# Two local attentions and two gated MLPs in one block, on shared tiles and banks, with each stage's first work placed inside the steps of the stage ahead

### What is the reference?

```python
x = x + _layernorm(_L0_attn_ref(_layernorm(x), ...))
x = x + _layernorm(_L0_ffn_ref(_layernorm(x), ...))     # the change lies in this part
x = x + _layernorm(_L1_attn_ref(_layernorm(x), ...))
x = x + _layernorm(_L1_ffn_ref(_layernorm(x), ...))

def _L0_ffn_ref(x, ...):                                # two layers of this
    h = shift_token(x)                                  # upper 64 channels come from the token before
    q, k, v = jnp.split(h @ wqkv, 3, axis=-1)           # 8 heads of 64
    q, k = rotary_xpos(l2norm(q) * qs, l2norm(k) * ksc)
    x = x + local_attention(q, k, v) @ wo               # windows of 64, softmax, causal
    h = layernorm(shift_token(x)) * lg + lb
    a, g = jnp.split(h @ w1 + b1, 2, axis=-1)           # 341 columns each
    x = x + (a * gelu(g)) @ w2 + b2
```

### What does the change do?

One block holds all four stages. Each stage is now a set of functions for each engine, and a stage is handed the functions of the stage behind it (`m`, `follower`), which it calls at given places. A `Room` holds one set of tiles and four PSUM tensors of two banks each, used by attentions and MLPs alike. The last step of attention is written out for TensorE. For the first pair of an MLP, `measure_first`, `root_first` and `scale_first` normalise it, `turn_first`, `take_first` and `low_first` turn and split it, and `hidden_first`, `gelu_first` and `gate_first` do its first products; `turn_first` and `key_first` of an attention are the transposes and the K product of its first sequence. Bodies that are only moved or indented anew are left out below, as are the tile declarations.

```diff
-def window_attention(nc, n_seq, x, z, w, c, layer, shift, entry, following, leaving_stage, behind):
+def window_attention(nc, ctx, room, n_seq, x, z, w, c, layer, shift, entry, leaving_stage, behind):
...
     # POOL
-                pipeline(pool, n_seq, step, 4, closing=lambda: following.open_pool(pool))
+            if back and back.last:
+                m.root_first()
+            if done and done.last:
+
+                ring_c.wait_filled(pool, "P1", done)
+                m.ones_first()
...
     # DVE, in step
             if back:
                 maxima(0, back)
+            if back and back.last:
+
+                m.measure_first()
+            if done and done.last:
+                m.low_first()
             if done:
                 normalised(1, done)
...
                 maxima(1, back)
                 ring_a.wait_filled(dve, "P0", back)
...
+            if back and back.last:
+                m.scale_first()
+            if done and done.last:
+                m.gate_first()
...
-                pipeline(dve, n_seq, step, 4, closing=lambda: following.open_dve(dve))
...
     # ACT, in step
                 taken("P1", done, pT[:, 1].rearrange("p s i q -> p (s i q)"))
                 y_taken(0, done)
+            if done and done.last:
+                m.take_first()
+                m.gelu_first()
...
     # PE
+        def last_step():
+
+            probs_transposed(1, last)
+            y_transposed(0, last)
+            m.turn_first()
+            m.hidden_first([("g", 0)])
+            attended(1, last)
+            short.wait_free(pe, "out", last)
+            output(last, [0])
+            ring_c.wait_drained(pe, "P1", last)
+            m.hidden_first([("a", 0), ("g", 1)])
+            y_transposed(1, last)
+            m.hidden_first([("a", 1)])
+            output(last, [1]).then_inc(short.filled.sem, 1)
...
-def gated_mlp(nc, n_seq, x, z, w, c, layer, shift, entry, following, next_weights):
+def gated_mlp(nc, ctx, room, n_seq, x, z, w, c, layer, shift, entry, attention, following, next_weights):
...
+    turned = ring("x", [room.bank("a", 0)], ["xnT"])
+    gate_in = ring("g", [room.bank("a", 1), room.bank("c", 1)], gates, gates)
+    linear_in = ring("a", [room.bank("c", 0), room.bank("b", 0), room.bank("b", 1)], linears, linears)
+    summed = ring("o", [room.bank("s", 0), room.bank("s", 1)], ["out"], ["out"])
...
     # POOL
+            attention.residual_added(pool)
+            nc.gpsimd.tensor_copy(shift.h[1][:, :, lower_half], quad(last, z)[:, :, lower_half]).then_inc(kept, 1)
+            entry.rsqrt(pool, "", last)
+            if next_weights:
+                next_weights.set_low(pool, range(0, 3))
+            if follower:
+                follower.low_first()
+            if next_weights:
+                next_weights.set_low(pool, range(3, 6))
+            if last_layer:
+                entry.rsqrt(pool, "y", first)
+                entry.residual(pool, first)
+                following.open_pool(pool)
...
     # DVE
+            copy_upper()
+            dve.wait_ge(kept, 1)
+            wait_apart(nc, dve, c, copied_up, 1, 2)
+            entry.measure_shifted(dve, last)
+            gated(1, first)
+            turned.wait_filled(dve, "xnT", first)
+            entry.scaled(dve, "", last, entry.shifted(last))
+            gated(2, first)
+            if follower:
+                follower.tables()
+            low_half(last)
+            add_out(first)
+            if follower:
+                dve.wait_ge(summed.drained.sem, summed.drained.done("out", first))
+                follower.copy_first()
+            else:
+                wait_apart(nc, dve, c, summed.drained.sem, summed.drained.done("out", first), 3)
+                entry.moments(dve, "y", first, [quad(first, z)[:, t] for t in range(QUAD)])
+            gated(0, last)
+            gated(1, last)
+            if last_layer:
+                entry.scaled(dve, "y", first, [quad(first, z)[:, t] for t in range(QUAD)])
+            gated(2, last)
+            if last_layer:
+                dve.wait_ge(rst.sem, rst.done("x", first))
+                following.open_dve(dve)
+            add_out(last)
+            if follower:
+                follower.keys_measured()
...
     # ACT
+            gelu(1, first)
+            gelu(2, first)
+            if next_weights:
+                next_weights.set_high(act, range(0, 3))
+            take(last)
+            gelu(0, last)
+            if follower:
+                follower.halve_first()
+            if next_weights:
+                next_weights.set_high(act, [3])
+            gelu(1, last)
+            if next_weights:
+                next_weights.set_high(act, [4])
+            gelu(2, last)
+            if next_weights:
+                next_weights.set_high(act, [5])
...
     # PE
+            hidden_products([("g", 2)], first)
+            attention.residual_added(pe)
+            shifted()
+            hidden_products([("a", 2)], first)
+            products([0, 1], first)
+            turn(last)
+            products([2], first).then_inc(summed.filled.sem, 1)
+            hidden_products([("g", 0), ("a", 0)], last)
+            if follower:
+                follower.turn_first()
+            hidden_products([("g", 1), ("a", 1), ("g", 2), ("a", 2)], last)
+            pe.wait_ge(copied_up, 1)
+            products([0, 1], last)
+            if follower:
+                linear_in.wait_drained(pe, "a0", last)
+                gate_in.wait_drained(pe, "g2", last)
+                follower.key_first()
+            products([2], last).then_inc(summed.filled.sem, 1)
+            if follower:
+
+                summed.wait_drained(pe, "out", last)
...
-        for layer in range(LAYERS):
-            window_attention(nc, n_seq, x, z, w, c, layer, shifts[layer], local[layer], gated[layer],
-                             None if layer else tokens, None if layer else c["latent_loaded"].start)
-            gated_mlp(nc, n_seq, x, z, w, c, layer, shifts[layer], gated[layer],
-                      latent if layer == LAYERS - 1 else local[layer + 1],
-                      None if layer else next_weights)
+        with nc.Block() as block:
...
+                w0_pe.set_up()
+                for stage in (w0_pe, m0_pe, w1_pe, m1_pe):
+                    stage.run()
```

More of the change, by code:

```diff
@@ new lines, in window_attention @@
+    qT, kT, probs, pT, inv_den, y, yT = room.qT, room.kT, room.probs, room.pT, room.inv_den, room.y, room.yT
+    h_high, h_low = Count(sem("h_high"), ["h"], ["h"]), Count(sem("h_low"), ["h"], ["h"])
+    ring_a = ring("a", [room.banks["a"]], a_order)
+    ring_b = ring("b", [room.banks["b"]], b_order)
+    ring_c = ring("c", [room.banks["c"]], c_order)
+    short = ring("short", [room.bank("s", i) for i in range(2)], short_order)
+    of = {job: r for r, order in ((ring_a, a_order), (ring_b, b_order), (ring_c, c_order),
+                                  (short, short_order)) for job in order}
@@ new lines, in window_attention, with moves @@
+    turn = Count(sem("turn"), turn_order, [], ["add.Q", "max.0", "max.1", "inv.0"], ["inv.1"])
+    gps = Count(sem("gps"), pool_order)
+    squared = Count(sem("squared"), ["K", "Q"])
+    biased = Count(sem("biased"), ["0", "1"], [], ["0", "1"])
+    setup, tables_done, stored = sem("setup"), sem("tables_done"), sem("stored")
+    moved = [sem(f"moved{u}") for u in range(2)]
+    z_copy, copied = entry.z_copy, entry.copied
+    def moves(seq):
+        return 16 * seq.number + (32 - 16 * seq.parity)
@@ new lines, in per_head, with sided, at, on_pool @@
+    def per_head(a):
+        return a.rearrange("p t (h d) -> p (t h) d", h=NH)
+    def sided(bank, width):
+        wide = bank[:, :].rearrange("p (s e) -> p s e", s=SIDES)[:, :, 0:PAIRS * width]
+        return wide.rearrange("p s (i e) -> p s i e", i=PAIRS)
+    def at(number):
+        return Seq(number, number % 2, n_seq) if 0 <= number < n_seq else None
+    first, last = at(0), at(n_seq - 1)
+    steps = [tuple(at(s - stage) for stage in range(4)) for s in range(n_seq + 3)]
+    def on_pool(pool, m):
+        def sin(kind, seq):
+            if seq.first and kind == "K":
+                pool.wait_ge(tables_done, 4 + 3 * first_layer)
+            if not seq.first:
+                pool.wait_ge(turn.sem, turn.done("add." + kind, seq.before()))
+            of[kind].wait_drained(pool, kind, seq)
+            for t in range(TILES):
+                nc.gpsimd.tensor_tensor(
+                    swapped[kind][:, t, :].rearrange("p (h a d) -> p h a d", a=2, d=HD // 2),
+                    raw[kind][:, t, :].rearrange("p (h a d) -> p h a d", a=2, d=HD // 2)[:, :, ::-1, :],
+                    table[:, t, 2 * "QK".index(kind) + 1, :].rearrange("p (a d) -> p a d", a=2)
+                    .unsqueeze(1).broadcast_to((P, NH, 2, HD // 2)), ALU.mult).then_inc(gps.sem, 1)
+        def power(kind, seq):
+            if kind == "Q" and not (isinstance(seq.number, int) and seq.number < 2):
```

(225 more changed lines are left out.)

1031 lines of the change are left out of this document (400 added, 631 removed).

### Where does the old version spend its time?

How to read it: one execution, slowest core, us unless ns; L and a number is a source line. 1 busy time by engine, 2 the same in 40 slices (tenths; PEclk the granted TensorE clock), 3 DMA queues, 4 the chain that set the end, 5 groups by cost and what they waited for, 6 DMA issues and landing times. The chain is left out here.

```text
span 574.6 us, 12136 instructions; the slowest of 8 cores (569.5 to 574.6 us)
## 1 busy us (share of the span) xinstructions
PE 488.7 (85%) x4619; PEld 403.5 (70%) x4619; DVE 371.7 (65%) x907; ACT 361.6 (63%) x853; POOL 294.3 (51%) x312
## 2 busy tenths in 40 slices
PE   7778878865779987866799877889999999999995
PEld 3566656643568877654588766678788887889995
DVE  3477778835978854549697653636576557747765
ACT  3789898733479864535868743368868757553431
POOL 5377888537867740349677501245456535421110
PEclk9799999967779988987889987989999999999998
DMA  5600000005111010000000100050000000000000
GB/s 130 202 2 3 1 1 2 3 0 160 29 29 29 14 25 1 1 1 19 20 1 20 35 5 1 0 148 2 1 2 2 1 2 2 2 2 1 11 10 19
DMA packets 14332, 13.50 MB, mean 23 GB/s; under 512 B 4034, under 2 KB 11970, under 8 KB 14146
## 3 DMA queue, kind: packets, MB, share of 16 engines
q1 hardware_dynamic: 14274, 12.72, 8.4%
HBM read 9.02 MB, written 0.52 MB: 17 GB/s over the span
## 5 line engine op out<-in xcount | busy, mean ns | idle before, releaser
L2126 ACT ACTIVATE l_probs<-l_act,l_neg_max 128x256 f32<-128x256 f32 (+1 forms) x128 | 52.0, 427 | 29.9 <-DVE l_neg_max L2055 28.2
L688 POOL TENSOR_TENSOR t_probs<-t_probs,t_neg_max 128x512 f32<-128x512 f32 x48 | 48.8, 1038 | 28.3 <-DVE t_neg_max L767 28.3
L2028 POOL TENSOR_TENSOR l_probs<-l_probs,l_sums 128x512 f32<-128x512 f32 x48 | 49.1, 1041 | 24.8 <-DVE l_sums L2079 24.7
L757 DVE SCALAR_TENSOR_TENSOR t_probs<-t_tanh_qk,token_pack_sb,t_dve 128x512 f32<-128x512 f32 x48 | 33.5, 740 | 27.3 <-ACT t_tanh_qk L881 27.3
L2055 DVE TENSOR_REDUCE l_neg_max<-l_act 128x2 f32<-128x512 f32 (+1 forms) x48 | 30.6, 679 | 18.4 <-PE l_act L2202 18.4
L2518 ACT ACTIVATE e_hT<-l_act 128x512 f32<-128x512 f32 x32 | 19.1, 597 | 32.7 <-PE l_act L176 32.7
L944 PE MATMUL t_act<-t_qk,t_q_kept 32*128 32x256 f32 (+1 forms) x256 | 29.0, 347 | 11.6 <-DVE t_probs L757 8.8
L2064 DVE COPY l_pT<-l_dve 128x512 f32<-128x512 f32 x48 | 30.7, 681 | 7.3 <-PE l_dve L2210 7.3
L1202 POOL TENSOR_TENSOR w_invQ<-w_lengthsQ,minus_half 128x16 f32<-128x16 f32 x8 | 30.3, 3782 | 9.8 <-DVE w_lengthsQ L1287 9.6
L881 ACT ACTIVATE t_tanh_qk<-t_act,t_inv_beta 128x512 f32<-128x512 f32 x48 | 30.9, 707 | 4.4 <-PE t_act L944 4.3
L944 PEld LDWEIGHTS t_act<-t_qk,t_q_kept 32*128 32x128 f32 x256 | 20.6, 189 | 16.7 <-ACT t_tanh_qk L881 6.8
(11 more groups left out here) (325 smaller groups left out, 1606.2 us busy)
## 6 DMA issues: line engine op xcount, KB each, us to landing
w_v_mid<-w_v SPq DMA_DIRECT2D x16, 130.0 KB, 2.3
wqkv_sb<-L_ffn_wqkv SPq DMA_DIRECT2D x2, 768.0 KB, 6.8
kv_up_sb<-L_attn_w_kv_up SPq DMA_DIRECT2D x1, 1024.0 KB, 7.7
e_sb<-L_ffn_w SPq DMA_DIRECT2D x1, 1024.0 KB, 6.0
e_sb<-L_ffn_w SPq DMA_DIRECT2D x8, 128.0 KB, 5.4
w_sb<-L_ffn_w SPq DMA_DIRECT2D x2, 341.0 KB, 7.1
wo_sb<-L_ffn_wo SPq DMA_DIRECT2D x2, 256.0 KB, 7.0
wq_sb<-L_attn_w_q SPq DMA_DIRECT2D x1, 512.0 KB, 8.8
```

Of the source, the lines that this page charges most:

```text
L688: nc.gpsimd.tensor_tensor(p, p, neg_max[:, j, 0:len(gs)].unsqueeze(2) .broadcast_to((P, len(gs), P * (t + 1))), ALU.add).then_inc(shifted. ...
L757: nc.vector.scalar_tensor_tensor(probs[:, j % SLOTS, :], tanh_qk[:, j % TANHS, :], alpha, to_dve.bank("bil" + name, back)[:, :], ALU.mult, ...
L2028: nc.gpsimd.tensor_tensor(p, p, sums[:, at, 0:len(hs)].unsqueeze(2) .broadcast_to((P, len(hs), P * (t + 1))), ALU.mult).then_inc(divided.s ...
L2126: ins = nc.scalar.activation(probs[:, at % SLOTS, s * width:(s + 1) * width], bank[:, s * width:(s + 1) * width], ACT.Exp, bias=neg_max[:, ...
```

### What were the times without the change?

| what | value |
|---|---|
| time, median of 3 runs | 575.42 us (575.02 to 575.93) |
| the profiled execution's own time | 576.41 us |
| its span on the slowest core | 574.6 us (core 5; the cores take 569.5 to 574.6) |
| busy on that core: PE, PEld, DVE, ACT, POOL | 85%, 70%, 65%, 63%, 51% |
| mean granted TensorE clock, core 5 | 0.928 |
| DMA, mean | 23 GB/s |

### Did it help?

Slower: a run takes 1.6% more time than it did.

| | before | after |
|---|---|---|
| time, median | 575.5 us (575.02 to 575.93, 4 runs) | 585.01 us (584.13 to 585.18, 4 runs) |
| ratio | | 1.0164 (95% interval 1.0152 to 1.0177) |
| span of the slowest core | 574.6 us | 582.9 us |
| mean granted TensorE clock, over the cores | 0.928 to 0.947 | 0.920 to 0.935 |
| busy PE, DVE, ACT, POOL on the slowest core | 488.7, 371.7, 361.6, 294.3 us | 491.1, 373.2, 361.6, 292.9 us |

The change costs 9.5 us. The engines' busy time grew by 2.4 us at most; what grew is waiting.

A forecast was written before the change was run, and what follows sets the result against it. At the three seams between stages a chain of short steps, not any engine, was taken to set the time. Gains of 0.3 + 6 + 2.6 = 9 us gave 566.5 us, range 560.5 to 571.5.

The forecast's parts named there:

- TensorE waits on a chain of short steps at the seams: Attention 0 into MLP 0, MLP 0 into attention 1, MLP 1 into latent attention: no engine sets the time; 9 us gained.
- The residual should come about 2 us later: Attention's end: products moved ahead and the wait for their low half stand before the last output, delaying the residual about 2 us.
- The chain from the residual to the second pair's first product is 9.2 us, not 11.5: Attention into MLP: first-pair work moved ahead shortens this chain by 2.3 us; second pair starts within 0.3 us of before.
- 6 us gained into attention 1: MLP 0 into attention 1: K projected inside the MLP's last products, so POOL's first rotation starts near 253, not 259.23 us.
- 2.6 us gained into the latent attention: MLP 1 into latent attention: products waiting before the second pair's transposes bring the first pair's add from 364.17 to near 361.6.
- The stated way to be slower: Interleaved products delay the residual 4 us at both attention ends, second pair late, middle gain lost: 578 us; slower 0.05.
- the middle seam: MLP 0 into attention 1: 6 us gain forecast, which shared banks and ScalarE's queue would eat in the slower case.

### Why was the prediction wrong: the work moved ahead stood in front of the chain in two in-order queues?

The main cause of the measured 9.5 us (575.5 to 585.01 us) is one call's place: the statistics of the MLP's first pair, with their wait for the shift transfers, stand ahead of `normalised(1)` in VectorE's order. With that call alone moved behind `normalised(1)` the kernel took 575.88 us, beside 574.93 for the kernel before.

How it costs so much, on the slowest core at the end of attention 0: VectorE waited 1.99 us for the transfers and measured for 1.3 us, so the normalised values came 3.4 us late, counted from the first of the last sequence's two score maxima. TensorE needs them for transposes that stand ahead of the last scores in its order; it idled 4.73 us, and in the 4.3 us after that its granted clock was 0.50, at which 32 score products took 1.99 us instead of 1.10. The second maximum came 5.1 us late, and the last sequence's softmax, output and residual (the add to `z`) come behind it. The Trainium skill's page "TensorE: Matmul & The Clock Gate" (What's actually happening) names 1.2 and 2.4 GHz as the idle and the busy state. By that page, the trace agrees: the granted clock was 0.50 behind the idle time, and 1.00 where the statistics had been moved. Attention 1 ends in the same way, with 9.74 us from maximum to maximum instead of 4.58.

Point by point:

- **"TensorE waits on a chain of short steps at the seams"** was right. The forecast then priced only the last step, where work was inserted on TensorE, and never the step before, where work was inserted on VectorE. In the trace before, the first pair's statistics ran at 221.99 us without waiting, and the forecast did not ask when their input lands if they are called at 213. The same trace has the third of the transfers that shift the pair by a token issued at 205.21 us over 7.10 us, which was the warning.
- **"The residual should come about 2 us later" is the step that failed.** Counted from that first maximum it came 8.5 us later in attention 0 (27.56 against 19.05 us) and 6.9 in attention 1 (27.44 against 20.52). In the medians of the eight cores it is 5.6 and 7.7. Of the 8.5, 5.1 are the late second maximum, a delay that the forecast put at nothing, and 3.4 lie in the last step; of the 6.9, 5.2 and 1.8. There, the MLP's first product waited 2.40 us for its low half in front of the last attention products; with that product alone moved behind the first half of the output, the kernel took 578.32 us and the residual came 3.9 and 3.7 us sooner (2.2 and 2.0 in the medians). The 2 us forecast for the last step were of the right order, with 3.4 and 1.8 on the slowest cores and 1.2 and 3.4 in the medians; what was missing is the late second maximum ahead of it, the larger part at each end.
- **"The chain from the residual to the second pair's first product is 9.2 us, not 11.5"** held in MLP 1 after the change (361.79 to 370.95 us, 9.16) and failed in MLP 0 (238.56 to 250.51, 11.95). There VectorE's four scalings took 3.90 us instead of 1.11, beside GpSimd's casts of the latent weights, for which the forecast has no term. With three casts moved behind, they took 1.11 again and the kernel 580.67 us. The Trainium skill's page "SBUF — State Buffer" (Who interferes with whom) says that a `tensor_scalar` of VectorE in a two-port mode and GpSimd share a pair of ports, and that the one that issues first blocks the other. The trace agrees in that GpSimd's casts began first (243.44 us, the scalings 243.58) and VectorE gave way; in which mode the scalings ran no run shows. So the second pair's first product, forecast within 0.3 us of where it was, came 8.3 us later (242.25 to 250.51).
- **"6 us gained into attention 1"**: the mechanism was right and the size was off. With a residual 2 us later and GpSimd starting 6 us earlier, the forecast meant 8 us saved between the two; the changed kernel saves 4.2 there (28.47 to 24.29), and 6.9 with the casts out of the way (28.47 to 21.61). With the statistics, the MLP's first product and the casts all moved behind, the median of the eight cores saves the 8 us (28.5 to 20.5).
- **"2.6 us gained into the latent attention"**: counted from the residual that meant 4.6 us saved, and 3.4 were (22.48 to 19.08; in the medians 21.4 to 19.8).
- **The stated way to be slower**, that interleaved products hold up the residual at the lower clock, named half of it. The interleaved product did cost 3.9 and 3.7 us at the ends of the slowest core, near the 4 it names, but the larger delay stood on VectorE, which it leaves out, and the middle seam was not eaten up: 4.2 us of it remained. It gave 578 us, and slower had a chance of 5%. The time was 585.

The sum then is +8.5 − 4.2 − 0.1 + 6.9 − 3.4 = +7.7 us between the first maximum of attention 0's end and the latent attention, where −9 was forecast; in the medians of the eight cores +5.6 − 3.8 + 0.5 + 7.7 − 1.6 = +8.4. The slowest spans differ by 8.3 us; on these cores the kernel after was 0.7 us ahead in front of this stretch and lost 1.2 behind it, for which no cause was looked for. With both the statistics and the MLP's first product moved back the kernel took 568.11 us (ratio 0.9885, 0.9855 to 0.9915), near the 566.5 forecast, and with the casts moved too 565.55. The forecast was made for neither of these two kernels.

Open: what part of a late second maximum is the lower clock by itself. It was not tried apart; the trace bounds it by the 1.8 us that the transposes, masks and scores took more. Putting back the wait alone, without the statistics, rests on a single execution (579.48 us, beside 576.88 for the kernel before). In its trace the reciprocal was 1.45 us late instead of 3.40, and these products took 1.6 us more all the same, so that the wait made 3.1 us of the 5.1 by which the second maximum was late, and the statistics the rest (3.0 of 4.6 in the medians).

### What carries over to other kernels?

Work that is moved ahead into an idle stretch must be placed by when its input lands, and not only by how long it takes: on an in-order engine a call whose input comes late holds back everything written behind it, and other engines idle, and may lose their clock, for an event that has nothing to do with them. For each inserted call, find in the trace before when its last input arrives, and put it behind every instruction of that engine that could run sooner. Check in the same way what runs on GpSimd beside VectorE's scalings.

### What did the runs show of the hardware?

- Four `tensor_scalar` of 128x128 on VectorE took 3.90 us beside GpSimd's subtractions and 1.11 without them; the subtractions took 1.24 us each there, and 1.27 each in the kernel before with no scaling beside them (2.54 us for two).
- The third shift transfer carries 0.5 KB, and its issue on the sync queue lasted 7.1 us in both kernels. What waited for it went on at 214.49 us, 9.6 us after that issue had begun at 204.92.
- An idle time of TensorE of 4.73 us in one place was followed by 4.3 us at a granted clock of 0.50, and one of 2.81 us, in the kernel with the wait alone put back, by 4 us at 0.57; behind an idle time of 1.36 us in that place, in the kernel before and in the one with the statistics moved, the clock stayed at 1.00.
- Cores that run the same program on their own sequences differ in such stretches by up to 1.8 us: from first maximum to last residual at attention 0's end, one core of the kernel after took 27.56 us and two took 25.78, with granted clocks from the second maximum on of 0.89 and 0.96.
